# A macaron block on eight cores: earlier asking for weights, additions moved to VectorE, joint last columns and a new order of stages

## The chip, the cores and the metric

The kernel runs on eight cores of one Trainium2 chip, cores 0 to 3 on one die and 4 to 7 on the other. Each core takes one half of one batch and sends nothing to another. The metric is the device time of the slowest core, in microseconds, as the median of several executions.

## The reference

Input x has 4 batches of 1024 tokens of 256 numbers, all float32. The whole is a local-attention block at half weight, an ordinary causal attention, and the same local-attention block again with the same weights:

```python
x = x + 0.5 * ffn(layernorm(x))        # "ffn1"
x = x + attn(layernorm(x))             # "attn"
x = x + 0.5 * ffn(layernorm(x))        # "ffn2"

def ffn(x):                            # DEPTH = 2 layers, 8 heads of 64, INNER = 512, HID = 682
    for l in range(2):
        h = shift_token(x)             # the second half of the columns comes from the token before
        q, k, v = split(h @ wqkv[l])   # 256 -> 3 * 512
        q, k = l2norm(q) * q_scale, l2norm(k) * k_scale
        q, k = rotary_xpos(q, k)       # q * cos + rotate_half(q) * sin, scaled
        o = local_attention(q, k, v)   # 128 queries see 256 keys, the block before and their own
        x = x + o @ wo[l]              # 512 -> 256
        h = layernorm(shift_token(x)) * ln_g + ln_b
        a, g = split(h @ w1[l] + b1[l])    # 256 -> 2 * 682
        x = x + (a * gelu(g)) @ w2[l] + b2[l]
    return x
```

attn has 16 heads of 16, root-mean-square norms of q and k, rotary positions, a causal softmax over the 1024 tokens and an output product Wo.

## The kernel before

**Work.** A token tile is 128 tokens (P). `local_block` is called twice (ffn1 and ffn2), `attention_block` once between. In ffn1 a core computes 2 layers of 8 tiles, numbered n = 0 to 15; in ffn2 only the tiles that its half of the output needs: n = 0 to 5 in layer 0 (n = 0 gives keys and values only) and n = 6 to 10 in layer 1. The feed-forward goes by groups of up to two tiles (256 columns): 8 groups in ffn1, 6 in ffn2. A float32 product is made of three products of rounded numbers (high by high, high by low, low by high: L721, L722, L723). ScalarE (ACT) rounds the high part, VectorE (DVE) subtracts it to get the low part; each weight passes once through both (ACT L949, DVE L1091).

**Stages of a tile.** RT loads its rows of the rotation table and RS (POOL) scales them; X and XN are the first layernorm, in ffn1 only (XN is the normalisation, DVE L1086); H is the transposed, shifted input (hT: ACT L935, DVE L1052); A1 is the product with wqkv (L721 to L723, `qkv`), in which ACT squares q and k (L972), DVE sums the squares (L1110) and multiplies with cosine and sine (L1118, L1125); AN is POOL's chain, one projection after the other: scale (L1262), power -1/2 (L1264), the addition of the cosine and sine products `by_cos` and `by_sin` (L1267), and the product with the inverse norm (L1273) into qk_tok; A2 transposes q and k (L729) and splits them; S are the scores of four pairs of heads (L750, DVE L1142), M the maxima, C the transposed scores and exponentials, PV the product with v, D1 and D2 the output product, E1, EN and E2 the second layernorm; FA and FB are the feed-forward's chunks 0 to 3 and 4 to 5, F2 its second product.

**The chunks.** HID = 682 is 5 chunks of 128 columns (HF = 5) and one of 42 (HT). For each chunk m PE makes first g then a (12 matmuls in all), ACT the gelu of g (L1029), DVE (a + b) * gelu (L1190), ACT the high part (L1038), POOL the low part actT_lo (L1295). The products of the last chunk have 42 output rows each; F2 reads 43 rows of it (one is constant 1 and carries the bias b2).

**Order.** Each engine runs all of its instructions in one fixed order. It comes from a table, `SCHEDULES`, for each of the three parts: `turns` gives each tile a time, `stages` an offset to each stage, `weights` the times at which pieces of weights are cast and split (stage WS), `once` those of things done once. `whole_plan` sorts them; ties and closeness decide the order only. `attention_block` has its own stages (A1, A2, R, C, PV, D, Y, E1, E2 by pairs of tiles; W, SET and WO once). Two neighbouring parts overlap: their plans are merged by time.

**Weights.** A layer's weights come in 13 pieces: 4 of wqkv (128x768, 384 KB), 2 of wo, 4 of w1 (128x682), 2 of w2 and a tail. They pass through `staged`, which has SLOTS = 3 slots. SP asks for piece n (stage WD) just after piece n - 3 is split, and waits for that:

```python
if n >= SLOTS:
    sp.wait_ge(piece_split, splits + n - SLOTS + 1)
load_piece(n)
if n == 2 * KD - 1:
    load_tables()
```

SP's order at the start is: x of tile 0, three constants (the band masks and others), x of tiles 1 to 7, pieces 0 to 2, the scales, RT of tile 0, piece 3, eight small tables, piece 4 and so on. `keep_running` (stage item `extra` of a schedule) puts a given number of matmuls of constants in front of a stage, whose results nobody reads.

## Time and profile before

| what | before |
|---|---|
| median of three executions | 1112.88 us |
| lowest and highest of them | 1106.86 and 1151.46 us |
| the profiled execution, its own time | 1114.63 us |
| its span, slowest core (core 2) | 1112.8 us |
| spans of cores 0 to 7 | 1106.6, 1101.7, 1112.8, 1109.2, 1095.2, 1099.1, 1111.3, 1109.2 us |
| granted TensorE clock of cores 0 to 7 | 0.873, 0.880, 0.860, 0.863, 0.897, 0.896, 0.873, 0.874 |
| busy, PE / DVE / ACT / POOL | 888.2 / 654.8 / 545.3 / 444.4 us |
| the same as shares of the span | 80 / 59 / 49 / 40% |
| the three parts on the time line, roughly | ffn1 to 470 us, attn to 750, ffn2 to 1113 |

The profile shows one execution on its slowest core. The span is the time from the first to the last instruction on that core; the execution's own time is 1.8 us longer. PE's busy time includes overlap of matmuls only once. The granted clock is the share of full speed that TensorE was allowed, as a mean over the span.

### The profile page before, as it was taken

The numbers are of one execution on the slowest core, as the hardware profiler recorded it, in microseconds if no ns is written. First come the engines' busy times: TensorE is split into PE (matmuls) and PEld (weight loads), VectorE is DVE, ScalarE is ACT, GpSimd is POOL, SyncE is SP. The second block draws the span as 40 slices with busy tenths as digits, with TensorE's granted clock in tenths as the row PEclk, the third lists the DMA queues.
The fourth block names the chain that finished last, engine by engine and source line by source line (L and its number), as shares of the span: only waits on it lengthen the run. The fifth ranks groups of instructions, "written<-read, shape, count | busy, mean of one in ns | idle before, by whom it ended". The sixth has DMA issues, their size and how long they took to land. (4 is left out here: it accounts for less than half of the span.)

```text
span 1112.8 us, 16787 instructions; the slowest of 8 cores (1095.2 to 1112.8 us)
## 1 busy us (share of the span) xinstructions
PE 888.2 (80%) x5841; PEld 745.3 (67%) x5841; DVE 654.8 (59%) x1832; ACT 545.3 (49%) x986; POOL 444.4 (40%) x585
## 2 busy tenths in 40 slices
PE   1479987988988888667888897995588886788996
PEld 1368886978777888656555554554467785667996
DVE  4777746566767653677888774124776425666342
ACT  2454654556565654324365756652464533454442
POOL 4766643645546522534212000026743124754121
PEclk9768877899999999968689998996798977777787
DMA  7220001000020012001000014000111200100000
GB/s 157 64 54 8 8 8 54 8 8 8 12 63 14 3 39 61 5 1 48 1 1 1 2 33 86 1 1 1 30 47 39 52 11 12 48 20 4 5 11 20
DMA packets 46980, 29.18 MB, mean 26 GB/s; under 512 B 29854, under 2 KB 42288, under 8 KB 46896
## 3 DMA queue, kind: packets, MB, share of 16 engines
q1 hardware_dynamic: 46896, 28.10, 9.9%
q8 instruction: 48, 0.79, 0.3%
q14 instruction: 36, 0.29, 0.1%
HBM read 25.73 MB, written 0.66 MB: 24 GB/s over the span
## 5 line engine op out<-in xcount | busy, mean ns | idle before, releaser
L1295 POOL TENSOR_TENSOR ffn_actT_lo<-ffn_act,ffn_actT_hi 128x256 fp32r<-128x256 f32 (+1 forms) x84 | 57.8, 694 | 148.9 <-ACT ffn_actT_hi L1038 148.3
L721 PE MATMUL ffn_work_ps<-ffn_hnT_hi,ffn_w_hi 128*128 128x256 f32 (+1 forms) x336 | 101.3, 302 | 12.6 <-DVE ffn_kA L1052 5.3
L989 ACT ACTIVATE ffn_probs<-ffn_st_ps 128x512 f32<-128x512 f32 (+1 forms) x108 | 59.6, 558 | 101.6 <-PE ffn_st_ps L775 100.8
L2062 DVE CUSTOM_DVE_ANT_0 attn_s_ps<-attn_s_ps,attn_rough_mask 128x512 f32<-128x512 f32 (+3 forms) x160 | 91.3, 629 | 17.4 <-PE attn_s_ps L1717 17.3
L723 PE MATMUL ffn_work_ps<-ffn_hnT_hi,ffn_w_lo 128*128 128x256 f32 (+1 forms) x336 | 98.9, 295 | 0.0
L722 PE MATMUL ffn_work_ps<-ffn_hnT_lo,ffn_w_hi 128*128 128x256 f32 (+1 forms) x336 | 98.7, 294 | 0.0
L721 PE MATMUL ffn_work_ps<-ffn_wqkv_hi,ffn_hT_hi 128*128 128x512 f32 x160 | 77.5, 485 | 22.0 <-DVE ffn_hT_lo L1052 15.0
L1264 POOL TENSOR_TENSOR ffn_inv<-ffn_inv,minus_half 128x8 f32<-128x8 f32 x53 | 89.7, 1692 | 4.4
L1700 PE MATMUL attn_st_ps<-attn_qT,attn_kT 128*128 128x256 f32 x288 | 77.8, 354 | 12.7 <-ACT attn_qT L1942 7.3
L1190 DVE SCALAR_TENSOR_TENSOR ffn_act<-ffn_work_ps,ffn_b,ffn_act 128x256 f32<-128x256 f32 (+1 forms) x84 | 38.7, 463 | 76.7 <-PE ffn_work_ps L723 49.3
L789 PE MATMUL ffn_o_ps<-ffn_v,ffn_probs 128*128 128x65 f32 x416 | 83.3, 292 | 0.0
L774 PE MATMUL ffn_st_ps<-ffn_qA,ffn_kA 128*128 128x256 f32 (+1 forms) x216 | 83.2, 386 | 0.0
L750 PE MATMUL ffn_s_ps<-ffn_kA,ffn_qA 128*128 128x256 f32 (+1 forms) x208 | 51.0, 330 | 39.6 <-DVE ffn_top L1142 35.7
L1700 PEld LDWEIGHTS attn_st_ps<-attn_qT,attn_kT 128*128 128x128 f32 x288 | 53.7, 207 | 36.9 <-ACT attn_probs L1897 17.0
L1142 DVE CUSTOM_DVE_ANT_0 ffn_s_ps<-ffn_s_ps,band 128x256 f32<-128x256 f32 (+1 forms) x176 | 69.0, 433 | 15.4 <-PE ffn_s_ps L750 15.2
L1283 POOL CAST ffn_kB<-ffn_kA 64x512 fp32r<-64x512 f32 x54 | 32.8, 607 | 108.9 <-ACT ffn_kA L935 108.9
L721 PEld LDWEIGHTS ffn_work_ps<-ffn_hnT_hi,ffn_w_hi 128*128 128x128 f32 x336 | 65.1, 194 | 16.2 <-DVE ffn_kA L1052 6.2
L787 PE MATMUL ffn_o_ps<-ffn_v,ffn_probs 128*128 128x65 f32 x368 | 75.2, 289 | 0.0
L1897 ACT ACTIVATE attn_probs<-attn_st_ps 128x512 f32<-128x512 f32 x96 | 55.2, 596 | 35.9 <-PE attn_st_ps L1709 23.0
L722 PE MATMUL ffn_work_ps<-ffn_wqkv_lo,ffn_hT_hi 128*128 128x512 f32 x160 | 71.8, 449 | 0.0
L723 PE MATMUL ffn_work_ps<-ffn_wqkv_hi,ffn_hT_lo 128*128 128x512 f32 x160 | 70.7, 442 | 0.0
L772 PE MATMUL ffn_st_ps<-band_bf,ident_bf 128*128 128x256 bf16 (+1 forms) x192 | 57.7, 300 | 14.8 <-ACT ffn_qB L997 8.7
(210 smaller groups left out, 2731.0 us busy)
## 6 DMA issues: line engine op xcount, KB each, us to landing
ffn_staged<-in_L_ffn_wqkv SPq DMA_DIRECT2D x16, 384.0 KB, 5.7
ffn_staged<-in_L_ffn_w SPq DMA_DIRECT2D x16, 341.0 KB, 3.7
ffn_rot<-in_rope_local SPq DMA_DIRECT2D x27, 128.0 KB, 4.1
ffn_staged<-in_L_ffn_wo SPq DMA_DIRECT2D x8, 256.0 KB, 4.8
ffn_x_shift<-x_tile SPq DMA_DIRECT2D x26, 63.5 KB
ffn_staged<-in_L_ffn_w SPq DMA_DIRECT2D x4, 384.0 KB, 3.5
x_tile<-in_L_attn_x SPq DMA_DIRECT2D x8, 128.0 KB, 4.0
ffn_staged<-in_L_ffn_w SPq DMA_DIRECT2D x4, 256.0 KB, 4.7
```

Source lines behind the costliest of these rows:

```text
L721: eng.matmul(out, ahi, bhi, start=(k == 0), stop=False)
L722: eng.matmul(out, ahi, blo, start=False, stop=False)
L723: last = eng.matmul(out, alo, bhi, start=False, stop=(k == len(parts) - 1))
L774: eng.matmul(out3, kA[:, h, a, :], queries(qA, h), start=False, stop=False)
L787: eng.matmul(out[:, m, :], probs[:, (j - 1) % 2, h, P:2 * P], v1[:, of_v(j - 1), h, :], start=True, stop=False)
L789: last = eng.matmul(out[:, m, :], probs[:, j % 2, h, 0:P], v1[:, of_v(j), h, :], start=starts(j), stop=True)
L989: eng.activation(probs[:, n % 2, h:h2 + 1:h2 - h, mine], st.of(use)[:, :, mine], ACT.Exp).then_inc(st.freed(use), 1)
L1142: last = eng.tensor_tensor_reduce(rough, rough, band[:, keys], 1.0, MASKED, ALU.add, ALU.max, top[:, n % 2, h:h + 1])
L1264: chain.step(eng.tensor_tensor(inv[:, n % 2, mine], inv[:, n % 2, mine], c["minus_half"][:, mine], ALU.pow))
L1295: eng.tensor_tensor(actT_lo[0:rows, m, 0:width], act[0:rows, m % 2, 0:width], actT_hi[0:rows, m, 0:width].bitcast(F32), ALU.subtract)\
L1700: last = eng.matmul(bank[:, m * PT:(m + 1) * PT], kT[:, h // 2, j * P:(j + 1) * P], qT[:, h // 2, h % 2, n % 2, :], start=True, stop=not m ...
L2062: last = eng.tensor_tensor_reduce(keys, keys, mask, 1.0, MASKED, ALU.add, ALU.max, to)
```

## The change

- **Weights.** In the first layer of each of ffn1 and ffn2 all four wqkv pieces are asked for at once: piece 3 (`ALONE`) goes to the room of `by_cos` and `by_sin` (`room`), with a semaphore of its own; the pieces behind it share the three slots. In ffn1 SP's order becomes: x of tile 0, pieces 0 to 3, the constants, eight small tables, the scales, x of tiles 1 to 7, RT of tile 0, and so on.
- **Additions.** In the first two tiles of a layer (`dve_adds`) the addition of L1267 is done by DVE, right behind the sine products: 15 times in all (one for each projection of these tiles; ffn2's n = 0 has one).
- **Last columns.** The last 42 columns of g and of a lie in one block of 128 weight columns (g in rows 0 to 41 of the result, a in rows 64 to 105, zero or unused between), one product instead of two. w1 is kept 704 columns wide (`WIDE`) with a and g exchanged, and the w1 pieces of index 0 come by two DMAs. The gelu of the last chunk writes rows 64 to 105, DVE waits for it by a semaphore of its own, and F2 reads rows 64 to 106.
- **Order.** XN, M, C and one S of ffn1 are later and one E1 is earlier; in attn R of part 3, D, Y, E1 and E2 are later and SET is earlier; in ffn2 most stages are slightly earlier, the wo and w1 splits of the first layer later, and FB, PV and RT of one group or tile each are moved. `keep_running` gets 2 matmuls before attn's A1(1, 0) and 6 before ffn2's FB(0).
- **pad_T**, a small table of the attention, is loaded and cast in stage WO instead of W, from memory of its own.
- Some buffers have other addresses.

The diff, cut to its core:

```diff
+    UP = P // 2
+    WIDE = HF * P + UP
...
+    ALONE = 3
+
+    def slot_turn(n):
+        return n - (n > ALONE)
+
+    def piece_before(n):
+
+        turn = slot_turn(n) - SLOTS
+        return None if n == ALONE or turn < 0 else turn + (turn >= ALONE)
+
+    def dve_adds(n):
+
+        return n - max(m for m in range(n + 1) if starts(m)) < 2
...
-            at = next(k for k, x in enumerate(timed) if x[1] == ("WS", n - SLOTS)) + 1 if n >= SLOTS else n
+            held = piece_before(n)
+            at = n if held is None else next(k for k, x in enumerate(timed) if x[1] == ("WS", held)) + 1
...
-            room_of = staged[:, piece % SLOTS, :]
+            room_of = (room[:, :, :, :].rearrange("p a g n -> p (a g n)")[:, 0:SLOT] if piece == ALONE
+                       else staged[:, slot_turn(piece) % SLOTS, :])
...
-                cols = slice(i * HID, (i + 1) * HID)
-                return room_of[:, 0:HID], w1_hi[:, k, cols], w1_lo[:, k, cols]
+                cols = slice((1 - i) * WIDE, (2 - i) * WIDE)
+                return room_of[:, 0:WIDE], w1_hi[:, k, cols], w1_lo[:, k, cols]
...
-            off, n = (0 if x == "a" else HID) + m * P, min(P, HID - m * P)
-            col = 2 * HF + (x == "g") if m == HF else m + HF * (x == "g")
-            return off, n, col
+
+            off = (WIDE + UP if x == "a" else 0) + m * P
+            if m == HF:
+                return off, slice(UP, UP + HT) if x == "a" else slice(0, HT), 2 * HF + (x == "g")
+            return off, slice(0, P), m + HF * (x == "g")
+
+        def inner(m):
+
...
-                for n in of_layer_0 if x_0 is not None else []:
-                    load_x(n)
-                    if n == 0 and prelude:
-                        prelude.load(sp)
+                waiting = of_layer_0 if x_0 is not None else []
+                if waiting:
+                    load_x(waiting[0])
...
-                        load(arrived, room_of, of("w1", layer)[k * P:(k + 1) * P, i * HID:(i + 1) * HID])
+                        source, tail = of("w1", layer)[k * P:(k + 1) * P, i * HID:(i + 1) * HID], HF * P
+                        if i == 1:
+                            load(arrived, room_of[:, 0:HID], source)
+                        else:
+                            load(arrived, room_of[:, 0:HT], source[:, tail:HID])
+                            load(arrived, room_of[:, UP:WIDE], source[:, 0:tail])
...
-                    if at == SLOTS:
-
+                    if at == ALONE + 1:
                         load_scales()
+                        for m in waiting:
+                            load_x(m)
                     if stage == "WD":
-                        if n >= SLOTS:
-
-                            sp.wait_ge(piece_split, splits + n - SLOTS + 1)
+                        held = piece_before(n)
+                        if held is not None:
+                            sp.wait_ge(piece_split, splits + held + 1)
                         load_piece(n)
+                        if n == ALONE and prelude:
+                            prelude.load(sp)
                         if n == 2 * KD - 1:
                             load_tables()
                     if stage == "RT":
...
-                        for x in "ga":
-                            off, n, _ = chunk(x, m)
+                        for x in "ga" if m < HF else "a":
+                            off = chunk(x, m)[0] if m < HF else HF * P
                             bank = work.fill(eng, (x, f, m))
-                            product(bank[0:n, 0:width], [(w1_hi[:, k, off:off + n], w1_lo[:, k, off:off + n],
-                                                       hnT_hi[:, k, 0:width], hnT_lo[:, k, 0:width])
-                                                      for k in range(KD)]).then_inc(work_ready, 1)
+
+                            product(bank[:, 0:width], [(w1_hi[:, k, off:off + P], w1_lo[:, k, off:off + P],
+                                                        hnT_hi[:, k, 0:width], hnT_lo[:, k, 0:width])
...
-                            use = ("g", n, m)
+                            use = ("g" if m < HF else "a", n, m)
                             eng.wait_ge(work_ready, work.fills(use))
 
                             act_lo.wait(eng, (n, m - 2) if m >= 2 else (n - 1, KH + m - 2))
-                            eng.activation(act[0:rows, m % 2, 0:width], work.of(use)[0:rows, 0:width], ACT.Gelu,
-                                           bias=b1[0:rows, layer_of(groups[n][0]), col:col + 1]).then_inc(work.freed(use), 1)
+                            eng.activation(act[chunk("a", m)[1], m % 2, 0:width], work.of(use)[rows, 0:width], ACT.Gelu,
+                                           bias=b1[rows, layer_of(groups[n][0]), col:col + 1])\
+                               .then_inc(work.freed(use) if m < HF else gelu_sem, 1)
...
+                            if dve_adds(n):
+                                eng.wait_ge(work.freed(use), work.turn(use))
+                                eng.tensor_tensor(by_cos[:, g, :], by_cos[:, g, :], by_sin[:, g, :],
+                                                  ALU.add).then_inc(rope_sem, 1)
...
-                            eng.wait_ge(work.freed(("g", n, m)), work.turn(("g", n, m)))
+                            if m < HF:
+                                eng.wait_ge(work.freed(("g", n, m)), work.turn(("g", n, m)))
+                            else:
+                                eng.wait_ge(tail_gelu.semaphore, tail_gelu.value(n))
...
-                            eng.wait_ge(work.freed(("qkv", n, g)), work.turn(("qkv", n, g)))
-                            eng.tensor_tensor(by_cos[:, g, :], by_cos[:, g, :], by_sin[:, g, :],
-                                              ALU.add).then_inc(rope_sem, 1)
+                            if not dve_adds(n):
+                                eng.wait_ge(work.freed(("qkv", n, g)), work.turn(("qkv", n, g)))
+                                eng.tensor_tensor(by_cos[:, g, :], by_cos[:, g, :], by_sin[:, g, :],
+                                                  ALU.add).then_inc(rope_sem, 1)
...
@@ -1341,9 +1394,9 @@
     "ffn1": {
         "from": 0.000, "pace": 1.000,
         "stages": [
-            ("X", -1.225), ("XN", -0.888), ("RT", 0.006), ("H", 0.593), ("RS", 0.796), ("A1", 1.093),
-            ("AN", 1.617), ("A2", 1.917), ("S", 2.342, 0), ("S", 2.498, 1), ("S", 2.583, 2), ("S", 2.887, 3),
-            ("M", 3.007), ("C", 4.376), ("PV", 4.802), ("D1", 5.195), ("D2", 5.530), ("E1", 6.029),
+            ("X", -1.225), ("XN", -0.476), ("RT", 0.006), ("H", 0.593), ("RS", 0.796), ("A1", 1.093),
+            ("AN", 1.617), ("A2", 1.917), ("S", 2.342, 0), ("S", 2.498, 1), ("S", 2.592, 2), ("S", 2.887, 3),
+            ("M", 3.074), ("C", 4.394), ("PV", 4.802), ("D1", 5.195), ("D2", 5.530), ("E1", 6.029),
...
+        "moved": [
+            (-0.335, "E1", 3)],
+        "extra": [
+],
...
-            ("PV", 4.849, 3), ("R", 5.189, 2), ("R", 5.320, 3), ("D", 5.540), ("Y", 6.187), ("E1", 6.438),
-            ("E2", 6.791)],
+            ("PV", 4.849, 3), ("R", 5.189, 2), ("R", 5.492, 3), ("D", 5.796), ("Y", 6.443), ("E1", 6.694),
+            ("E2", 7.047)],
         "once": [
-            ("ONCE", -1.269), ("W", 0.264), ("SET", 1.822), ("WO", 3.792)],
+            ("ONCE", -1.269), ("W", 0.264), ("SET", 1.640), ("WO", 3.792)],
...
+        "extra": [
+            (2, "A1", 1, 0)],
...
-            ("S", 3.109, 0), ("S", 3.267, 1), ("S", 3.492, 2), ("S", 3.692, 3), ("M", 3.898), ("C", 5.260),
-            ("PV", 5.654), ("D1", 5.977), ("D2", 6.525), ("E1", 6.949), ("EN", 7.042), ("E2", 7.571),
-            ("FA", 7.755), ("FB", 8.262), ("F2", 9.051)],
+            ("S", 3.109, 0), ("S", 3.207, 1), ("S", 3.432, 2), ("S", 3.632, 3), ("M", 3.838), ("C", 5.200),
+            ("PV", 5.594), ("D1", 5.903), ("D2", 6.461), ("E1", 6.889), ("EN", 6.982), ("E2", 7.508),
+            ("FA", 7.693), ("FB", 8.238), ("F2", 8.991)],
         "weights": [
-            ("qkv", -0.200, 0.000), ("o", 5.014, 3.488), ("1", 5.557, 3.854), ("2", 6.900, 6.163)],
+            ("qkv", -0.200, 0.000), ("o", 5.529, 3.488), ("1", 5.749, 3.854), ("2", 6.900, 6.163)],
         "turns": [
             1.934, 2.997, 3.985, 5.028, 6.030, 7.027, 11.830, 12.867, 13.860, 14.921, 15.958],
...
+        "moved": [
+            (0.172, "FB", 2), (-0.059, "PV", 1), (0.215, "RT", 2)],
...
+            (6, "FB", 0)],
...
-                load_once(tables_in, pad_T_in, pads["pad_T"].rearrange("m p q -> p m q"))
...
+                        load_once(pad_in, pad_T_in[:, :, :], pads["pad_T"].rearrange("m p q -> p m q"))
...
-                        eng.tensor_copy(pad_T[:, :, :], pad_T_in).then_inc(w_tab, 1)
+                    if stage == "WO":
+                        eng.wait_ge(pad_in, 16)
+                        eng.tensor_copy(pad_T[:, :, :], pad_T_in[:, :, :]).then_inc(w_tab, 1)
```

## Rows read from the trace of the kernel before

**Rows 1.** Span and granted clock of each core (core, us, clock)

```profile
core 2: 1112.8 us, clock 0.860
...
core 4: 1095.2 us, clock 0.897
```
**Rows 2.** Windows of core 2: busy us of each engine (instructions), PEclk, DMA

```profile
100.00:200.00 100.00, 88.00 (x539) 78.62 (x539) 62.19 (x173) 51.21 (x89) 48.33 (x67) 0.78 0.08 22
...
200.00:300.00 100.00, 90.30 (x648) 80.48 (x647) 61.10 (x180) 56.59 (x103) 55.10 (x73) 0.97 0.04 9
```
**Rows 3.** Waits of PE by releaser: us in total, times, longest

```profile
PE ffn_work_ps L729 <- POOL ffn_qk_tok L1273: 34.0, 7, 10.0
```
**Rows 4.** Timeline of SP's queue, ACT, DVE, PE, 13 to 59: start, us, [idle before<-releaser]

```profile
13.52 1.82 ACT L949 ACTIVATE ffn_wqkv_hi<-ffn_staged 128x768 fp32r<-128x768 f32 x2 [0.40 <-DMA ffn_staged<-in_L_ffn_wqkv]
...
14.13 0.34 SPq L641 DMA_DIRECT2D ffn_staged<-in_L_ffn_wqkv  x1
...
18.15 0.84 ACT L949 ACTIVATE ffn_wqkv_hi<-ffn_staged 128x768 fp32r<-128x768 f32 x1 [2.82 <-DMA ffn_staged<-in_L_ffn_wqkv]
...
19.90 2.83 DVE L1086 TENSOR_SCALAR x_tile<-x_tile,ffn_x_mv,ffn_x_rstd 128x256 f32<-128x256 f32 x1
...
23.21 0.77 PE L721 MATMUL ffn_work_ps<-ffn_wqkv_hi,ffn_hT_hi 128*128 128x512 f32 x1 [15.01 <-DVE ffn_hT_lo L1052]
...
38.09 0.77 ACT L949 ACTIVATE ffn_w_hi<-ffn_staged 128x682 fp32r<-128x682 f32 x1 [6.03 <-DMA ffn_staged<-in_L_ffn_w]
...
58.48 0.78 PE L721 MATMUL ffn_work_ps<-ffn_wqkv_hi,ffn_hT_hi 128*128 128x512 f32 x1
```
**Rows 5.** Timeline of POOL and PE, ffn2's second tile

```profile
769.47 1.26 POOL L1267 TENSOR_TENSOR ffn_room<-ffn_room 128x512 f32<-128x512 f32 x1
...
770.87 1.04 POOL L1273 TENSOR_TENSOR ffn_qk_tok<-ffn_room,ffn_inv 128x512 f32<-128x512 f32 x1
...
772.01 1.94 PE L729 MATMUL ffn_work_ps<-ident,ffn_qk_tok 128*128 128x128 f32 x8 [8.72 <-POOL ffn_qk_tok L1273]
```
**Rows 6.** Timeline, POOL beside DVE with two SBUF inputs

```profile
53.12 2.00 POOL L1267 TENSOR_TENSOR ffn_room<-ffn_room 128x512 f32<-128x512 f32 x1
...
955.07 1.33 DVE L1091 TENSOR_TENSOR ffn_wo_lo<-ffn_staged,ffn_wo_hi 128x512 fp32r<-128x512 f32 x2 [0.49 <-ACT ffn_wo_hi L949]
...
955.05 1.67 POOL L1264 TENSOR_TENSOR ffn_inv<-ffn_inv,minus_half 128x8 f32<-128x8 f32 x1
```
**Rows 7.** Timeline of PE, ffn2's first tile and its second layer

```profile
755.39 1.94 PE L729 MATMUL ffn_work_ps<-ident,ffn_qk_tok 128*128 128x128 f32 x8 [3.77 <-issue]
...
933.90 1.94 PE L729 MATMUL ffn_work_ps<-ident,ffn_qk_tok 128*128 128x128 f32 x8 [7.28 <-POOL ffn_qk_tok L1273]
```
**Rows 8.** Matmuls of the 42 last columns: group of one kind, ends of two series

```profile
L721 PE MATMUL ffn_work_ps<-ffn_hnT_hi,ffn_w_hi 128*42 128x256 f32 x48 | 14.9, 310 | 3.9 <-DVE ffn_kA L1052 3.6 <-ACT ffn_qB L997 0.4
...
454.48 0.28 PE L721 MATMUL ffn_work_ps<-ffn_hnT_hi,ffn_w_hi 128*42 128x256 f32 x1
...
455.75 0.29 PE L723 MATMUL ffn_work_ps<-ffn_hnT_hi,ffn_w_lo 128*42 128x256 f32 x1
...
911.66 0.41 PE L721 MATMUL ffn_work_ps<-ffn_hnT_hi,ffn_w_hi 128*42 128x256 f32 x1
...
914.01 0.31 PE L723 MATMUL ffn_work_ps<-ffn_hnT_hi,ffn_w_lo 128*42 128x256 f32 x1
```
**Rows 9.** Timeline of POOL and PE, the last group's chunks

```profile
1094.78 0.73 POOL L1295 TENSOR_TENSOR ffn_actT_lo<-ffn_act,ffn_actT_hi 128x256 fp32r<-128x256 f32 x1 [0.95 <-ACT ffn_actT_hi L1038]
...
1101.34 0.39 PE L721 MATMUL ffn_work_ps<-ffn_w_hi,ffn_actT_hi 128*128 128x256 f32 x1 [1.97 <-POOL ffn_actT_lo L1295]
```
**Rows 10.** Timeline of ACT and PE around the fourth piece in ffn2

```profile
681.32 0.84 ACT L949 ACTIVATE ffn_wqkv_hi<-ffn_staged 128x768 fp32r<-128x768 f32 x1 [3.10 <-DMA ffn_staged<-in_L_ffn_wqkv]
...
684.10 1.22 PE L1700 MATMUL attn_st_ps<-attn_qT,attn_kT 128*128 128x256 f32 x4 [6.54 <-ACT attn_qT L1942]
```
**Rows 11.** Timeline of POOL, the cast of pad_T

```profile
445.61 0.82 POOL L2136 CAST attn_pad_T<-attn_v_next 128x768 bf16<-128x768 f32 x1
```

89 lines of the change are left out of this document (45 added, 44 removed).

## The prediction

> **What bounds the kernel now.** I read the clocks of the cores first, because they say how far a time can be trusted to an edit: core 2 sets the span at a granted clock of 0.860, core 4 is 17.6 us shorter at 0.897 [rows 1]. The work of the eight is the same, so 0.037 of clock goes with 17.6 us, about 4.8 us for each 0.01. Then the table of engines: TensorE (PE) is busy 80% of the span, the others 59, 49 and 40%. So PE is the bound in most stretches, and what is left, some 225 us, is its idle time. The windows tell where it is the bound: between 200 and 300 us it is busy 90.3 of 100 [rows 2], and there only PE work that is taken away shortens anything. Last the waits of PE. The largest that this change aims at is the transposition of q and k (L729) on POOL's last product (L1273), 34.0 us in only 7 waits [rows 3]: those 7 are the starts of layers, where no earlier tile's work can fill PE. The first wait of all is 15.0 us, for hT_lo [rows 4].
>
> **The start.** Today three wqkv pieces are asked for, and the fourth goes out only at 14.13, when the first has been split and its slot is free; ACT then sits 2.82 us for it and casts it at 18.15. Behind it on DVE stands the normalisation of x (L1086), 2.83 us for 256 columns, most of which it must have been held, then hT_lo, and PE starts at 23.21 [rows 4]. After the change the fourth piece rides with the first three into the still empty room of the rope products. The second piece landed 1.25 us behind the first (the cast at 13.52 had waited for it 0.40), and the second and third cast end at 15.34; the fourth is cast by some 16.6 and split near 18. XN is moved behind the first H, so the 2.83 us come after hT_lo instead of before. I put the first A1 at 19.7: -3.5 us. Bounds: 0, if the constants, which now come behind 1.5 MB of weights, or x1 and the rotation of tile 0, which go behind all eight small tables, become the last to arrive; -5.2, if PE starts right behind the split at 18. SP's queue is the thing to count here: a DMA takes it 0.34 us at 14.13 and not less elsewhere, so x1 to x7 wait behind 3 constants, 8 tables and 2 scales. They cost nothing as long as tile 1's transposition, today far behind PE's start, has its x by then. The next stop is the first w1 piece, whose cast waits for its DMA until 38.09 [rows 4]; it is asked for about as much earlier as the slots come free, so most of the 3.5 us should survive.
>
> **VectorE adds.** In the first two tiles of a layer POOL's chain per projection is scale, power, add (L1267), product (L1273). In ffn2's second tile the second projection's add starts at 769.47 and its product at 770.87, and PE gets the operand at 772.01 after 8.72 us of idling [rows 5]. The add takes POOL 1.26 us, 1.40 with the gap behind it. Taken by DVE it lies beside the power: there both sin products are done long before the power ends. DVE pays some 0.67 us each, by its nearest rows with two SBUF inputs of 128x512, the splits at 955.07 [rows 6]. Tile 1 has two projections in a row on POOL, so -2.5 (two times 1.40 less 0.3 for DVE's own next reduce, which comes later by the add); tile 0 has only k, -1.4, out of the 3.77 us at 755.39 [rows 7]. Layer 0 of ffn2: -3.9. In layer 1 of ffn2 PE waits 7.28 us at 933.90 [rows 7] for the same chain, but work of the layer before shares both engines (POOL serves an edge tile's statistics in front of it, and a feed-forward chunk queues behind the new adds on DVE): half of 2 x 2.8, -2.8. In ffn1's first two tiles the same chain stands behind PE's start; the weights' casts and splits limit those tiles too, so I take half of a full 2 x 2.5 less a share, -2.0. In ffn1's second layer PE is busy with the layer before, and DVE gets 2.6 us more to do: +0.5. Sum -8.2, bounds 0 and -13.
>
> At this point a row speaks for caution. A POOL add beside DVE's splits of two SBUF inputs took 2.00 us at 53.12 instead of 1.27; yet at 955.05 a power took its ordinary 1.67 while DVE ran two splits in 1.33 beside it [rows 6]. By the second pair the new adds pass beside the power undisturbed, by the first one of the two engines is held. The Trainium skill, "SBUF — State Buffer", section "Who interferes with whom", sides with the first: a DVE instruction with two SBUF inputs and a GpSimd instruction that reads SBUF exclude each other, whichever starts later waiting for the whole of the other. By that rule the add would stand behind a power, and the sum would be some 4 us smaller; the pair at 955.05 doesn't agree with it, the pair at 53.12 does.
>
> **Joint last columns.** The last 42 columns of g and of a become one product of 128 columns: 6 matmuls fewer in each of 14 groups, 84 in all. What one costs is the distance from start to start, not its length, since they overlap: from 454.48 to 455.75 eleven steps are 0.115 each (length 0.28), from 911.66 to 914.01 they are 0.214 each (length 0.41). The mean length of all 48 of one kind is 310 ns [rows 8], a fifth of the way from 0.285 to 0.41, so the mean distance is about 0.135 and 84 of them are 11.3 us. Not all of it comes through. At the end of a group the last chunk goes gelu, product, cast, and POOL's actT_lo, and POOL is spaced 1.68 us a chunk (0.73 busy, 0.95 idle) while PE needs 12 x 0.135 = 1.6. At the very end PE waits 1.97 us for that chain [rows 9]: the joint product frees the g half at the time of today's, the a half 0.8 us sooner, of which POOL, still busy with the chunk before, lets through 0.3. So bounds -4.2 (14 x 0.3) and -11.3; in ffn1 the next stage's products lie between, so I take the middle, -7.7. The new wait of DVE for tail_gelu is no new order: the gelu came first before, too. The wider w1 splits (704 for 682 columns) are 3% longer each: nothing.
>
> **The fourth piece in ffn2.** ACT waits 3.10 us for it at 681.32, and PE 6.54 us at 684.10, since ACT's q of the attention stands behind that cast [rows 10]. Asked for with the others it is there: -3.1; 0 if the wait ahead of it was for a slot that the attention still holds. In ffn1's second layer the piece still waits for a slot, and PE's wait there stays.
>
> **The rest.** Eight more filling matmuls: 8 x 0.115 to 0.214, +1.0 to +1.7; +1.0, since PE stands at both places. pad_T's cast, 0.82 us of POOL [rows 11], leaves a crowded stretch for one where POOL has nothing due; its user comes some 45 us later, and without that cover it would cost the 0.8 and its DMA. SET's code is moved, not POOL's order, so its blocking memset stays. In the attention R, D, Y, E1 and E2 go later by about a quarter of a stage, behind ffn2's casts; in ffn2 most stages go 0.06 earlier. M later in ffn1 gives PE something between the scores. No row prices a new order; the nearest are single waits of PE, as that of 3.77 us [rows 7], one gained or lost, so -4 to +4, and I take 0.
>
> **Sum.** -3.5 - 8.2 - 7.7 - 3.1 + 1.0 = -21.5. The profiled execution took 1114.6 (span 1112.8), so 1093.1; it lies 1.7 above the median of the three, so against the median 1091.4. I say 1092.
>
> **Rivals.**
> 1. The chain of chunks hides the joint columns (-4.2 instead of -7.7), and the start only moves its wait, to x1, the rotation or the first w1 piece (-1 instead of -3.5), with half the adds' gain lost (-4): 1103. For it: ACT's 38.09 row and POOL's 0.95 us of idling per chunk, against it PE's 90% in ffn1. Milder mixtures lie at 1097 to 1103. Chance 0.27.
> 2. The two engines exclude each other as at 53.12: the adds give 4 us less, 1096. Chance 0.12.
> 3. The other side: the clock. Between 100 and 200 us PE runs at 0.78 and does 539 instructions in 88.0 busy us, between 200 and 300 at 0.97 it does 648 in 90.3 [rows 2]. The clock rises near 190, behind the dense end of ffn1's first layer. If the new order and the thinner column work keep PE at the lower level through 200 to 300, its 90 us become 90 x 0.97 / 0.78 = 112: 22 us, the whole gain, and 1113; through 300 to 400 too, 1135. It decides once more than some 100 us of the full-clock stretch fall back. Against it: the change closes gaps. Chance 0.08, half of it slower than before by over 2%.
> 4. Everything comes through at its better bound, and fewer gaps warm the clock by 0.01: 1080. Chance 0.10.
> 5. The forecast, 1086 to 1097: 0.43.
>
> **How the numbers follow.** 2% of 1112.9 is 22.3 us, about what a measurement tells from no change; the line is 1090.6, just below my forecast. Faster by over 2%: two fifths of case 5, all of case 4 and a little of the mixtures, 0.33. Slower by over 2%: half of case 3, 0.04. Within: 0.63. The range leaves out the far end of case 4, the worst of case 1 and case 3: 1080 to 1108.
>
> **What would show it.** PE's first L721 at 19 to 20 instead of 23.21, the third tile's at 53 instead of 58.48 [rows 4]. No L1267 rows at the starts of layers, a DVE row of 0.67 to 0.7 in its place, and PE's waits on L1273 down from 34 us to some 24. No 128*42 rows. ACT's DMA wait near 681 gone. Wrong if the first A1 starts no earlier than 22, if DVE's adds take over 1.5 us, if PE's waits on actT_lo or on act grow by what the columns save, or if the clock between 200 and 400 is below 0.95.

## The result and the profile after

| | before | after |
|---|---|---|
| median of six executions | 1113.56 us | 1140.93 us |
| lowest and highest | 1106.86, 1151.46 | 1124.77, 1163.67 |
| ratio, 95% interval | | 1.0212 [1.0145, 1.0279] |
| profiled execution: own time, span | 1114.63, 1112.8 | 1138.1, 1136.0 |
| busy PE / DVE / ACT / POOL | 888.2 / 654.8 / 545.3 / 444.4 | 911.8 / 666.9 / 550.6 / 425.6 |

The change made the kernel about 2% slower; the forecast was 1092 with a range to 1108. The ratio compares fast executions: in some executions of either kernel the cores of one die have a lower clock than the others and the time is longer, and the profiled execution of after is such a slow one. The page of after: the header, the engines, and the granted clock in 40 slices.

```profile
span 1136.0 us, 16647 instructions; the slowest of 8 cores (1099.8 to 1136.0 us)
PE 911.8 (80%) x5765; PEld 767.1 (68%) x5765; DVE 666.9 (59%) x1849; ACT 550.6 (48%) x988; POOL 425.6 (37%) x570
PEclk9768886989989999869689998987677766777787
```

PE has 76 instructions fewer (84 less 8) and is busy longer: the clock is lower. By core, where [rows 1] stand for before:

```profile
core 0: 1136.0 us, clock 0.825
...
core 7: 1099.8 us, clock 0.895
```

Core 0 shares with core 1 a low clock from 791 us on, so rows of after are read on core 7, of the die with the higher clock, and set beside core 4 of before (0.897, 1095.2 us). At these two like clocks after is 4.6 us longer (1099.8 for 1095.2); the other cores of after lose more.

**The start.** Core 7's timeline, where [rows 4] stand for before:

```profile
9.97 0.84 ACT L992 ACTIVATE ffn_wqkv_hi<-ffn_room 128x768 fp32r<-128x768 f32 x1
...
13.44 3.29 SPq L660 DMA_DIRECT2D x_tile<-in_L_attn_x  x7
...
16.66 0.43 DVE L1125 BATCH_NORM_STATS2 ffn_x_bn<-x_tile 128x6 f32<-128x256 f32 x1 [3.88 <-DMA x_tile<-in_L_attn_x]
17.22 2.66 DVE L1135 TENSOR_TENSOR ffn_wqkv_lo<-ffn_staged,ffn_wqkv_hi 128x768 fp32r<-128x768 f32 x3
20.99 0.42 DVE L1096 TENSOR_TENSOR ffn_hT_lo<-ffn_work_ps,ffn_hT_hi 128x256 fp32r<-128x256 f32 x1
21.55 0.76 PE L764 MATMUL ffn_work_ps<-ffn_wqkv_hi,ffn_hT_hi 128*128 128x512 f32 x1 [7.82 <-DVE ffn_hT_lo L1096]
```

The fourth piece is cast at 9.97 instead of 18.15, over 8 us earlier. But SP asks for x of tiles 1 to 7 only at 13.44, behind constants, tables and scales, and DVE stands 3.88 us before the statistics of x1 (5.3 to 7.8 us on the other cores). They are not urgent. The three splits and hT_lo that PE wants are behind them on the same queue. The start differs between cores, so one core does not show it. Core 7, the earliest of before too, has this there:

```profile
20.11 0.77 PE L721 MATMUL ffn_work_ps<-ffn_wqkv_hi,ffn_hT_hi 128*128 128x512 f32 x1 [11.30 <-DVE ffn_hT_lo L1052]
```

PE's first product with wqkv on all eight cores of one profiled execution each (the last three kernels are experiments below):

| | cores 0 to 7, us | mean |
|---|---|---|
| before | 20.7, 22.4, 23.2, 21.1, 21.6, 23.0, 20.7, 20.1 | 21.6 |
| after | 24.8, 24.1, 23.9, 24.5, 25.7, 23.2, 25.1, 21.6 | 24.1 |
| old_order | 25.8, 25.2, 27.1, 24.5, 25.0, 24.6, 27.3, 23.2 | 25.3 |
| x_first | 18.7, 19.0, 19.5, 18.2, 18.5, 18.2, 18.6, 18.6 | 18.7 |
| old_x_first | 19.1, 17.8, 18.6, 17.9, 18.6, 17.9, 18.2, 18.2 | 18.3 |

PE starts 2.5 us later than before in the mean, and earlier on no core.

**The additions.** The group of DVE's new adds, and PE's waits for q and k ([rows 3] of before: 34.0 us in 7):

```profile
L1174 DVE TENSOR_TENSOR ffn_room<-ffn_room 128x512 f32<-128x512 f32 x15 | 10.4, 692 | 0.5
...
PE ffn_work_ps L772 <- POOL ffn_qk_tok L1326: 24.5, 9, 6.9
```

692 ns each, as forecast, and the wait is 9.5 us smaller. The page gives POOL's power a mean of 1694 ns, against 1692 before.

**ffn2's fourth piece.** PE's wait there, 6.54 us before [rows 10], is 3.32:

```profile
679.66 1.19 PE L1753 MATMUL attn_st_ps<-attn_qT,attn_kT 128*128 128x256 f32 x4 [3.32 <-issue]
```

**Two new waits.** First ffn1 near 320 us. After, core 7:

```profile
319.40 0.79 ACT L992 ACTIVATE ffn_w_hi<-ffn_staged 128x704 fp32r<-128x704 f32 x1 [2.74 <-DMA ffn_staged<-in_L_ffn_w]
320.21 1.01 ACT L1040 ACTIVATE ffn_qB<-ffn_work_ps 8x1024 fp32r<-8x1024 f32 x1
321.32 0.55 PE L764 MATMUL ffn_work_ps<-ffn_w_hi,ffn_actT_hi 128*128 128x256 f32 x1 [4.32 <-DVE ffn_w_lo L1135]
```

and before, core 4:

```profile
322.26 1.01 ACT L997 ACTIVATE ffn_qB<-ffn_work_ps 8x1024 fp32r<-8x1024 f32 x1
326.65 0.77 ACT L949 ACTIVATE ffn_w_hi<-ffn_staged 128x682 fp32r<-128x682 f32 x1 [1.91 <-DMA ffn_staged<-in_L_ffn_w]
327.96 0.39 PE L721 MATMUL ffn_work_ps<-ffn_w_hi,ffn_actT_hi 128*128 128x256 f32 x1 [1.63 <-ACT ffn_v L964]
```

M is now later than the cast of the fourth w1 piece. ACT waits 2.74 us for that piece's DMA with M's work (qB) behind it, and PE waits 4.32 us instead of 1.63. Then the end of ffn2's first second-layer tiles. After, core 7:

```profile
1012.94 0.29 DVE L1213 BATCH_NORM_STATS2 ffn_bn<-x_tile 128x6 f32<-128x128 f32 x1 [2.88 <-DMA ffn_x_shift<-x_tile]
1013.10 1.01 ACT L1040 ACTIVATE ffn_qB<-ffn_work_ps 8x1024 fp32r<-8x1024 f32 x1
1013.70 0.69 DVE L1096 TENSOR_TENSOR ffn_qB<-ffn_work_ps,ffn_qA 64x512 fp32r<-64x512 f32 x1
...
1014.17 0.40 PE L815 MATMUL ffn_st_ps<-band_bf,ident_bf 128*128 128x256 bf16 x1 [3.33 <-ACT ffn_qB L1040]
```

and before, core 5:

```profile
1012.34 0.69 DVE L1052 TENSOR_TENSOR ffn_qB<-ffn_work_ps,ffn_qA 64x512 fp32r<-64x512 f32 x1 [0.60 <-ACT ffn_qA L935]
...
1013.78 0.50 PE L750 MATMUL ffn_s_ps<-ffn_kA,ffn_qA 128*128 128x256 f32 x2 [1.26 <-DVE ffn_kA L1052]
...
1014.78 1.01 ACT L997 ACTIVATE ffn_qB<-ffn_work_ps 8x1024 fp32r<-8x1024 f32 x1
...
1015.85 0.28 PE L772 MATMUL ffn_st_ps<-band_bf,ident_bf 128*128 128x256 bf16 x1 [1.57 <-ACT ffn_qB L997]
...
1016.11 0.29 DVE L1164 BATCH_NORM_STATS2 ffn_bn<-x_tile 128x6 f32<-128x128 f32 x1 [0.55 <-issue]
```

PE waits for ACT's cast of qB, and ACT has this cast behind its six of q and k of tile 10, which run back to back in both kernels: from PE's transposition of q and k (A2 of tile 10) to this matmul (C of tile 8) it is 5.44 us in both. What changed is what PE does in between. By turn and offset a score, S(10, 0), was due at 15.958 + 3.109 = 19.067, ahead of C(8) at 13.860 + 5.260 = 19.120, and split the wait in two, 1.26 and 1.57. With the new offset C(8) is at 19.060, ahead of the score, and meets the whole wait, 3.33 us. On DVE two more have changed places: A2(10) is due at 15.958 + 2.770 = 18.728, and E1(6) was at 11.830 + 6.949 = 18.779; with 6.889 it is at 18.719, so the statistics, which wait 2.88 us for a shift by DMA, stand in front of DVE's part of q and k of tile 10. PE's 3.33 us do not depend on that, since it waits for ACT; it shows where the score is in front again, in experiment 6.

**The clock.** Behind the wait near 320 us it falls. Windows 335 to 345 us: after core 0, then after with M put back (the run m_back below), core 0. Columns as in [rows 2].

```profile
335.00:345.00 10.00, 7.84 (x33) 7.26 (x33) 5.02 (x10) 3.38 (x5) 5.67 (x6) 0.50 0.28 77
```

```profile
335.00:345.00 10.00, 7.87 (x68) 7.33 (x67) 5.96 (x23) 4.57 (x8) 6.81 (x9) 1.00 0.02 6
```

The busy time is the same and the instructions are half as many: 0.50 is the lower level, 1.2 GHz, and 1.00 the upper. PE's share of busy time hides this; the count of instructions shows it. Core 7 of after has the same right behind its wait:

```profile
321.00:331.00 10.00, 9.68 (x44) 8.77 (x44) 4.67 (x11) 1.88 (x5) 7.38 (x8) 0.54 0.05 13
```

In the last third cores 2 to 7 have stretches at the lower level of at most some 16 us, while cores 0 and 1, which set the time of this execution, stand at 0.81 or below nearly throughout from 791 us on.

### The profile page after: what moved, and what is told of

Its sections match the earlier page's. It is cut to its first block and busy times, and to the rows that moved or that the text cites. A ratio compares the mean times of both kernels' runs of the same rounds, so it can differ in the third digit from the quotient of the medians.

```text
span 1136.0 us, 16647 instructions; the slowest of 8 cores (1099.8 to 1136.0 us)
## 1 busy us (share of the span) xinstructions
PE 911.8 (80%) x5765; PEld 767.1 (68%) x5765; DVE 666.9 (59%) x1849; ACT 550.6 (48%) x988; POOL 425.6 (37%) x570
## 5 line engine op out<-in xcount | busy, mean ns | idle before, releaser
L764 PE MATMUL ffn_work_ps<-ffn_hnT_hi,ffn_w_hi 128*128 128x256 f32 (+1 forms) x308 | 94.5, 307 | 8.0 <-DVE ffn_kA L1096 3.0
L764 PE MATMUL ffn_work_ps<-ffn_wqkv_hi,ffn_hT_hi 128*128 128x512 f32 x160 | 80.1, 501 | 23.6 <-DVE ffn_kA L1096 12.3
L765 PE MATMUL ffn_work_ps<-ffn_hnT_lo,ffn_w_hi 128*128 128x256 f32 (+1 forms) x308 | 92.4, 300 | 0.0
L766 PE MATMUL ffn_work_ps<-ffn_hnT_hi,ffn_w_lo 128*128 128x256 f32 (+1 forms) x308 | 92.4, 300 | 0.0
L1316 POOL TENSOR_TENSOR ffn_inv<-ffn_inv,minus_half 128x8 f32<-128x8 f32 x53 | 89.8, 1694 | 4.4
L832 PE MATMUL ffn_o_ps<-ffn_v,ffn_probs 128*128 128x65 f32 x416 | 85.4, 298 | 0.0
L830 PE MATMUL ffn_o_ps<-ffn_v,ffn_probs 128*128 128x65 f32 x368 | 77.2, 295 | 0.0
L765 PE MATMUL ffn_work_ps<-ffn_wqkv_lo,ffn_hT_hi 128*128 128x512 f32 x160 | 74.2, 464 | 0.0
L766 PE MATMUL ffn_work_ps<-ffn_wqkv_hi,ffn_hT_lo 128*128 128x512 f32 x160 | 73.6, 460 | 0.0
L793 PEld LDWEIGHTS ffn_s_ps<-ffn_kA,ffn_qA 128*128 128x128 f32 x208 | 37.5, 220 | 48.3 <-issue 37.8
```

Of the source, the lines that this page charges most:

```text
L764: eng.matmul(out, ahi, bhi, start=(k == 0), stop=False)
L765: eng.matmul(out, ahi, blo, start=False, stop=False)
L766: last = eng.matmul(out, alo, bhi, start=False, stop=(k == len(parts) - 1))
L793: last = eng.matmul(out, qA[:, h, i % RQ, :], keys, start=True, stop=True)
L830: eng.matmul(out[:, m, :], probs[:, (j - 1) % 2, h, P:2 * P], v1[:, of_v(j - 1), h, :], start=True, stop=False)
L832: last = eng.matmul(out[:, m, :], probs[:, j % 2, h, 0:P], v1[:, of_v(j), h, :], start=starts(j), stop=True)
```

## The experiments

A ratio is against the kernel before, on the same chip at the same time. The runs fall into groups taken on five chips, and after was not run again in them, so where two ratios of different groups are set against each other (with 1.0212 always), the difference is less sure than either. Where the order table alone is edited, only its lines are shown.

**1. The order taken back, and the order alone.** old_order is after with this in all three parts (its `moved` and `extra` empty too); order_only is before with the opposite edit.

```diff
-SCHEDULES = { ...offsets of after... }
+SCHEDULES = { ...offsets of before... }
```

> The changed kernel with the order of stages of before in all three parts (and without the eight extra matmuls); the other edits stay. Theory A, the new order is what costs: the queries' cast qB stands ahead of the w1 casts again, PE's waits of 4.3 us at F2 near 321 and of about 3 us ahead of the transposed scores near 886 and 1014 fall to about 1.6, and the mean time lies at or under the kernel before, 1090 to 1112. Theory B, the joint columns and the additions bring the cost (or the clock that they let fall): it stays slower than before, 1125 to 1140. Theory C, only the chip's clock differs from run to run: about 1125 with cores of the same clock equal to before.

> The kernel before with the new order of stages alone. Theory A: slower than before by 1 to 3%, 1120 to 1145, with the waits behind the w1 casts in it. Theory B: within 0.5% of before, 1108 to 1118. Theory C: no change at equal clock.

Measured: old_order 0.9954 [0.9937, 0.9972], order_only 1.0246 [1.0222, 1.0271]. The whole loss is in the order and its few added matmuls, by two routes: 1.0212 / 0.9954 = 1.026, some 28 us, and order_only by itself; the rest of the change is worth half a per cent, about 5 us. In order_only the slowest core is on average 27 us longer than before's (1132.2 for 1105.5) and the median core 15 us: the cores no longer agree.

**2. x1 to x7 ahead of the tables**, in after and in old_order:

```diff
 if n == ALONE and prelude:
     prelude.load(sp)
+if n == ALONE:
+    for m in waiting: load_x(m)
...
-    for m in waiting: load_x(m)      # behind load_scales()
```

> The changed kernel with x of tiles 1 to 7 asked for behind the constants and ahead of the eight tables. If the start's gain was lost to VectorE's statistics of x1 (which stand in front of the splits of wqkv and waited 3.88 us for their DMA), the first product with wqkv starts near 18 instead of 21.5 and the time falls by 3 to 4 us against the changed kernel. If the constants or the rotation of tile 0 are last, it starts at 20 or later and nothing changes.

> The changed kernel with the order of stages of before and, besides, x of tiles 1 to 7 asked for ahead of the tables. The old order alone gave 0.9954 of before. If the start's gain adds to it: first wqkv product near 18 and 3 to 4 us less, ratio near 0.991 to 0.993. If a new wait takes it (DMA of the first w1 piece, or the clock): 0.995.

Measured: 1.0136 [1.0075, 1.0198], and 0.9929 [0.9903, 0.9954] with the old order. In x_first, core 1, the waits for x1 are gone, and PE starts 5.4 us earlier than in after in the mean of the cores (18.7 for 24.1):

```profile
14.11 0.42 DVE L1126 BATCH_NORM_STATS2 ffn_x_bn<-x_tile 128x6 f32<-128x256 f32 x1
...
19.00 0.77 PE L765 MATMUL ffn_work_ps<-ffn_wqkv_hi,ffn_hT_hi 128*128 128x512 f32 x1 [3.85 <-DVE ffn_hT_lo L1097]
```

That x1 held the start is shown. What the start is worth at the end is not: with the old order it comes 7.0 us earlier (25.3 to 18.3), and the ratio falls by 0.0025, about 2.8 us, with intervals that touch. In after 5.4 us at the start went with some 8 us of the time, more than they are, between two groups of runs.

**3. M of ffn1 back**, in after:

```diff
-("M", 3.074), ("C", 4.394) ... ("S", 2.592, 2)
+("M", 3.007), ("C", 4.376) ... ("S", 2.583, 2)
```

> The changed kernel with M, C and the third S of ffn1 back at the offsets of before, all else as changed. Theory A: PE's wait of 4.3 us near 321 falls to about 1.6, the half-clock stretch behind it (on all cores at 335 to 345) goes, and the first feed-forward block ends 6 to 9 us earlier. Theory B: less than 2 us.

Measured: 1.0118 [1.0078, 1.0158]. The 4.32 us wait is down to 1.3 (core 0) and 1.15 (core 7), and the window above is at the upper level. C and one score go back with M here, so the three are not told apart. Together they cost some 0.9% within the new order, 10 us, between two groups of runs with some 0.2 to 1.7% as the interval; M's longer wait is 2.7 us of it (4.32 less 1.63). The lower level behind the wait is shown by the windows; what it costs at the end is not, as the next experiment tells.

**4. The order part by part**, each before with one part's table of after:

> The kernel before with the new order in ffn1 alone. The whole new order cost 2.5% of before. If M behind the w1 casts (ACT waits for their DMA with the queries' cast behind it) carries it: PE's wait near 325 is 4 us, the first feed-forward block ends 1 to 2 us later than before although its first 300 us gain some 4 us, and the time is 5 to 12 us above before. If the cost sits in the attention and ffn2: within 3 us of before.

> The kernel before with the new order in the attention alone (R of the last part, D, Y, E1, E2 later; SET earlier; two extra matmuls). If the late D and Y cost: the last normalised tile of the attention comes 4 to 8 us later than before, and the time is 5 to 15 us above before. If not: within 3 us.

> The kernel before with the new order in ffn2 alone (most stages 0.06 earlier, splits of wo and w1 later, FB and RT moved, six extra matmuls). If the later w1 splits stand in front of the queries' casts as in ffn1: waits of PE of 3 us ahead of transposed scores near 880 and 1012, and 5 to 12 us above before, with the time lost after 800. If not: within 3 us.

Measured: ffn1 0.9976 [0.9947, 1.0004], attn 1.0008 [0.9984, 1.0031], ffn2 1.0170 [1.0110, 1.0229]. Their product is 1.0154, short of the 1.0246 of all three. ffn1's order alone costs nothing, although it has the same wait near 320 us on all cores (4.2 to 4.35 us) and the lower level for 10 us behind it. Core 4 of order_ffn1, and its window:

```profile
323.43 0.55 PE L721 MATMUL ffn_work_ps<-ffn_w_hi,ffn_actT_hi 128*128 128x256 f32 x1 [4.24 <-DVE ffn_w_lo L1091]
...
324.00:334.00 10.00, 10.00 (x43) 9.01 (x43) 4.56 (x10) 1.45 (x3) 7.98 (x8) 0.50 0.03 6
```

So that wait with the low stretch behind it is not by itself the loss, unless other places of ffn1's order gained as much, of which best2 below gives no sign. ffn2's order is bad by itself, some 19 us for an expected 5 to 12. Two of its cores are apart:

```profile
core 5: 1126.7 us, clock 0.876
core 6: 1107.1 us, clock 0.892
core 7: 1124.6 us, clock 0.877
```

Window 1025 to 1065 of cores 5 and 3 of order_ffn2:

```profile
1025.00:1065.00 40.00, 35.41 (x170) 33.35 (x168) 14.06 (x44) 16.10 (x32) 6.05 (x13) 0.53 0.01 4
...
1025.00:1065.00 40.00, 37.93 (x332) 36.96 (x333) 15.93 (x54) 19.95 (x42) 6.05 (x13) 1.00 0.03 9
```

Cores 5 and 7 run some 38 us at the lower level, PE some nine tenths busy (core 7: 37.23 of 40 us, at 0.53 too), and in that window they do 170 and 185 matmuls for core 3's 332; these two cores are the slowest of the eight. All eight have the wait of 3.3 us just before, core 3 too (core 5):

```profile
1028.60 0.39 PE L772 MATMUL ffn_st_ps<-band_bf,ident_bf 128*128 128x256 bf16 x1 [3.33 <-ACT ffn_qB L997]
```

Such a stretch, of 34 to 38 us, also stands on cores 1, 3 and 6 of order_only, 4 and 5 of m_back and 1 of x_first, and on no core of before, old_order, old_x_first, order_ffn1 or order_attn. It stands on none of the profiled execution of after either, whose slowest cores lose at 0.81 and below from 791 us on: that order_only and after lose nearly the same says nothing of a common way. The slowest of eight cores sets the time, so a stretch counts in full when one core has it.

**5. M of ffn2**: put early alone in before, and put back in order_ffn2.

```diff
-("M", 3.898)
+("M", 3.838)     # m_ffn2_only; order_ffn2_m_back has the opposite edit
```

> The kernel before with one number changed: M of ffn2 at 3.838 instead of 3.898, so that PE and ACT come to M of a tile ahead of A1 of the tile after next, instead of behind it. Theory M: this alone is most of what ffn2's new order costs (1.7% of before): PE waits 4 us for a bank ahead of one A1 near 808 where it was 1.1, half-clock stretches of 14 us instead of 7 stand there, and the time is 1.2 to 2% above before. Theory W: the later splits of wo and w1 (or the moved FB, or the extra matmuls) cost it, and this stays within 0.4% of before.

> The kernel before with the new order in ffn2, but M back at 3.898. Theory M: within 0.4% of before, no stretch of 38 us at half clock behind 1020 on any core. Theory W: 1 to 2% above before, as with the whole of ffn2's order.

Measured: 1.0083 [1.0063, 1.0102] and 1.0044 [1.0029, 1.0059] (order_ffn2: 1.0170). In these rows it is M(2) and A1(4): A1(4) is due at 6.030 + 1.844 = 7.874, and M(2) was at 3.985 + 3.898 = 7.883; with 3.838 it is at 7.823, ahead. The same holds for M of tiles 1, 3 and 6 and A1 two tiles on. PE then finds M's inputs not ready with A1's work behind. PE's waits and ACT's cast in m_ffn2_only, core 4 (cores 2 to 5 of before have no wait of PE above 1.9 us between 798 and 819):

```profile
804.70 0.77 PE L750 MATMUL ffn_s_ps<-ffn_kA,ffn_qA 128*128 128x256 f32 x2 [2.91 <-DVE ffn_top L1142]
...
812.05 0.77 ACT L949 ACTIVATE ffn_w_hi<-ffn_staged 128x682 fp32r<-128x682 f32 x1 [3.48 <-DMA ffn_staged<-in_L_ffn_w]
...
814.56 0.38 PE L729 MATMUL ffn_work_ps<-ident,ffn_top 128*8 128x128 f32 x1 [3.74 <-DVE ffn_top L1142]
```

and in before, core 4:

```profile
804.74 0.78 PE L721 MATMUL ffn_work_ps<-ffn_wqkv_hi,ffn_hT_hi 128*128 128x512 f32 x1
...
806.59 0.77 ACT L949 ACTIVATE ffn_w_hi<-ffn_staged 128x682 fp32r<-128x682 f32 x1 [3.58 <-DMA ffn_staged<-in_L_ffn_w]
...
812.03 0.27 PE L729 MATMUL ffn_work_ps<-ident,ffn_top 128*8 128x128 f32 x1
```

ACT's wait for a w1 piece is there in both. DVE's maxima (ffn_top) stand behind the split of that piece; before, A1 filled PE's time under it, and with M ahead of A1 nothing does.

It shows in the clock from 800 to 815, against core 4 of before:

```profile
800.00:815.00 15.00, 6.45 (x31) 5.30 (x32) 11.12 (x28) 6.66 (x14) 7.89 (x8) 0.60 0.44 125
```

```profile
800.00:815.00 15.00, 11.13 (x49) 8.61 (x47) 12.13 (x27) 9.92 (x17) 7.01 (x11) 0.77 0.32 100
```

The median core loses it too (1109.5 for 1101.4 us). One number of the table moved by 0.06 costs 9 us; 1.2 to 2% were expected of it if M was most of the loss, so it is about half.

order_ffn2_m_back holds E1(6) and the score S(10, 0) in their new places. All its eight cores have a wait of 4.26 to 4.27 us before C(8), and none has the long low stretch. Core 5:

```profile
1025.03 0.28 PE L772 MATMUL ffn_st_ps<-band_bf,ident_bf 128*128 128x256 bf16 x1 [4.27 <-ACT ffn_qB L997]
```

**6. The wait at 1027 alone**, order_ffn2 with one score a little earlier:

```diff
-"moved": [..., (0.215, "RT", 2)],
+"moved": [..., (0.215, "RT", 2), (-0.020, "S", 10, 0)],
```

> The kernel before with the new order of ffn2, but the first scores of its last tile, S(10, 0), back in front of C(8), as before (in the new order they stand behind it). If the long stretch at half clock from 1020 hangs on PE's one wait of 3.3 us ahead of C(8), which nothing fills any more: the wait splits into two of under 2 us, no core has the stretch of 38 us, and the ratio falls from 1.017 to 1.007 to 1.010, as for M alone. If it hangs on M's place or on the amount of gaps before it: the stretches of 38 us stay and the ratio is 1.014 to 1.020.

Measured: 1.0089 [1.0058, 1.0119]. The time came as expected and the 38 us are gone, but not for the reason given: the wait did not split into two small ones, as in before. It is one of 4.23 to 4.27 us on all eight cores, in front of the score, because DVE's kA is late behind the statistics that wait for the shift (core 2):

```profile
1029.07 0.80 PE L750 MATMUL ffn_s_ps<-ffn_kA,ffn_qA 128*128 128x256 f32 x2 [4.26 <-DVE ffn_kA L1052]
...
1025.00:1065.00 40.00, 34.05 (x267) 32.39 (x268) 16.85 (x55) 19.94 (x40) 6.52 (x15) 0.87 0.02 5
```

Here and in order_ffn2_m_back a longer wait was not followed by the long low stretch, so the length of the wait does not decide. What of the 9 us between the two runs (1.0170 to 1.0089) is chance of the clock and what is the place of the score is not told apart.

**7. The rest of the change, split.** old_no_adds is old_order with `dve_adds` false; adds_only is before with the adds moved; joint_only is before with joint columns, with the wider w1 pieces that come by two DMAs, pad_T later and some other buffer addresses; ws_only is before with ffn2's later splits.

```diff
+if dve_adds(n):                               # adds_only, DVE behind the sine products
+    eng.tensor_tensor(by_cos[:, g, :], by_cos[:, g, :], by_sin[:, g, :], ALU.add)...
...
-("o", 5.014, 3.488), ("1", 5.557, 3.854)      # ws_only
+("o", 5.529, 3.488), ("1", 5.749, 3.854)
```

> The changed kernel with the order of before and without the additions on VectorE (POOL makes all of them again). With them the ratio to before was 0.9954. If the additions are worth what was forecast for ffn2 (6 us, some 0.55%), it goes to 1.000 to 1.003, and PE's waits on the product with the inverse norm are back at 7 to 9 us in ffn2. If VectorE and POOL exclude each other, so that the additions gain little: 0.995 to 0.998.

> The kernel before with the additions of the first two tiles of a layer on VectorE, nothing else. Forecast for them: -8.2 us, 0.9926; from the pair with the old order, 0.990. If VectorE and POOL exclude each other: 0.996 to 0.998. If only the slowest core's clock made the pair differ: 0.994 to 0.998.

> The kernel before with the joint last columns (and pad_T loaded later), none of the other edits. Forecast for them: -7.7 us, 0.993. If the chain of chunks hides them: 0.996 to 0.999. If they make it slower, as the old order without additions hints (1.0056): 1.001 to 1.006, with longer waits for actT_lo (the last chunk's gelu and product now start together) or a lower clock where PE has less to do.

> The kernel before with the splits of wo and w1 in ffn2's first layer at their new times, nothing else. With M back, the new order of ffn2 is 1.0044. If the later splits make the rest (VectorE does them in front of what A1 of tile 4 waits for, 2.7 us at 815): 1.003 to 1.006. If the earlier S and C or the extra matmuls make it: 0.999 to 1.001.

Measured: old_no_adds 1.0056 [1.0022, 1.0090], where the change less adds and order was expected to gain, adds_only 0.9901 [0.9877, 0.9926], joint_only 1.0042 [1.0015, 1.0070], ws_only 0.9997 [0.9973, 1.0020]. The adds are worth 1% by both routes (0.9954 / 1.0056 = 0.990), 11 us. The joint columns save PE 6 us of busy time, and the kernel is not faster but up to 0.7% slower; pad_T and the pieces in two DMAs are in that number, and no run separates them. The waits for the last low part in joint_only (core 4), and in ws_only (core 3), which has the old columns:

```profile
PE ffn_work_ps L760 <- POOL ffn_actT_lo L1344: 8.6, 4, 2.6
```

```profile
PE ffn_work_ps L721 <- POOL ffn_actT_lo L1295: 6.2, 4, 2.0
```

PE comes earlier to the chain of gelu, product, cast and low part, and waits for it longer: 2.4 us. The four-piece start with joint columns (old_no_adds) against joint columns alone: 1.0056 to 1.0042, nothing gained.

**8. Better versions.** best1 is x_first with M of ffn2 and tile 11's M of ffn1 put back; best2 has ffn1's new order with that M and the old order elsewhere; best3 is before with the adds, the four pieces, x first and that order of ffn1, without joint columns.

```diff
-"moved": [(-0.335, "E1", 3)],
+"moved": [(-0.335, "E1", 3), (-0.080, "M", 11)],     # ffn1, in all three
```

> The changed kernel with three mends: x of tiles 1 to 7 ahead of the tables, M of ffn2 back at 3.898, and M of ffn1's twelfth tile (n = 11) ahead of the casts of w1 (whose DMA it waited for). If these three hold all of the cost: the start's 3.5 us, ffn1's new order (4 to 5 us by tile 8) and the rest add to the old order's gain, ratio to before 0.985 to 0.990. If the attention's or ffn2's other moves cost as well: 0.995 to 1.005.

> The changed kernel with the old order in the attention and in ffn2, ffn1's new order with M of its twelfth tile ahead of the casts of w1, and x of tiles 1 to 7 ahead of the tables. The old order with x ahead was 0.9929. If ffn1's new order keeps the 3 to 5 us that it has by the third feed-forward group: 0.988 to 0.990, the fastest of all. If they go to the slowest core's clock or to the next part's fixed wait for its normalised tiles: 0.992 to 0.994.

> The kernel before with the additions on VectorE, all four first wqkv pieces asked for ahead with x of tiles 1 to 7 ahead of the tables, and ffn1's new order with M of its twelfth tile ahead of the casts of w1; no joint columns, the attention and ffn2 in the old order. If the joint columns cost as alone: 0.985 to 0.990, clearly under 0.9919. If they are free beside the other edits: 0.991 to 0.994.

Measured: 1.0002 [0.9992, 1.0011], 0.9919 [0.9894, 0.9945] and 0.9875 [0.9854, 0.9896], 1092.89 us. best1 was expected at 0.985 to 0.990 if the three causes were all; they are not. best2 is no better than old_x_first (0.9929), so ffn1's new order with M(11) back neither gains nor loses. The last is faster than both kernels, by less than 2%. Its PE starts between 18.1 and 19.7, and its cores lie between 1085.6 and 1094.4 us at clocks of 0.894 to 0.909.

## Why the prediction was wrong

- **The start (-3.5, bounds 0 and -5.2).** The sign was wrong: PE started 2.5 us later in the mean of the cores (24.1 for 21.6), outside both bounds and by the prediction's own sign of being wrong ("no earlier than 22"). The cause is one that the bounds named: x1, behind tables and scales. The wrong sentence is that x1 to x7 "cost nothing as long as tile 1's transposition ... has its x by then". It asked when PE needs x1, not what DVE holds back while it waits for it. With x first PE starts at 18.7 in the mean, near the place forecast (19.7). That a start of 3.5 us comes through to the end is not borne out either: 7.0 us gave about 2.8.
- **The adds (-8.2, bounds 0 and -13).** Right in sign, mechanism and nearly in size: -11. 692 ns for the 0.67 us forecast, PE's waits down to 24.5 us for the 24 forecast. Rival 2, by which an add stands behind the power, is not borne out: the adds took 691 to 694 ns also where a power had begun before them. One power that began 0.04 us behind an add, on core 0 at 34.52, took 2.19 us for its usual 1.67, but powers of 1.94 and 2.12 us stand on core 2 of before too, without such adds. The rule of the Trainium skill, "SBUF — State Buffer", section "Who interferes with whom", by which the two engines exclude each other and the later one waits, doesn't agree with the adds' 692 ns beside a power; with the one power of 2.19 us it would.
- **Joint columns (-7.7, bounds -4.2 and -11.3).** The measured +0.4% [0.15, 0.70], some +5 us, is outside the bounds. The product is gone, but the chain behind it has its own pace, as rival 1 had it; that the term could be above zero was not allowed for. How much of it is the chain, the other order of g and a, the pieces in two DMAs and pad_T is open.
- **The fourth piece in ffn2 (-3.1).** PE's wait fell by 3.2 us [rows 10]. Whether it lasts to the end was not run by itself; together with the start it gave nothing measurable in old_no_adds.
- **"No row prices a new order ... so -4 to +4, and I take 0".** This is the step that failed: order_only measured +27 us, with the eight extra matmuls in it. The term was bounded by single waits of PE. What it left out is what an item that changes places uncovers: behind it on an in-order queue others wait with it, and the gap that it filled is empty. Such exchanges are in the rows above: M of ffn1 behind the w1 casts; M ahead of A1 in ffn2, where A1 had filled PE's time; C(8) ahead of S(10, 0), where the score had split a wait; E1(6) ahead of A2(10) on DVE. M of ffn2 is isolated in both directions (+9 us alone, 1.0170 to 1.0044 taken out). M of ffn1 was put back only together with C and a score, and its wait costs nothing in order_ffn1. The last two stand in order_ffn2_m_back, which is at 1.0044, so with the rest of ffn2's order but the old M they cost some 5 us.
- **Rival 3, the clock, on the other side (0.08).** It named the right resource and the wrong place and price. Between 200 and 300 us the clock held: 1.00 on core 7. From 300 to 400 it was 0.91 on seven of after's cores and 0.93 on the other, for 0.95 to 1.00 before. But order_ffn1 has 0.90 to 0.91 there and loses nothing. In ffn2 it fell in several kernels for 34 to 38 us, on some cores only. Core 7 of after:

```profile
200.00:300.00 100.00, 86.07 (x622) 75.92 (x621) 64.88 (x181) 57.69 (x107) 53.10 (x71) 1.00 0.06 16
300.00:400.00 100.00, 84.86 (x570) 74.83 (x569) 60.43 (x161) 55.99 (x99) 45.08 (x60) 0.91 0.06 17
```

Against 300 to 400 of core 4 before, 0.98 and 627 instructions, PE does 57 fewer in about the same busy time; some 10 of them are matmuls that the joint columns save.

**Put together**, with the sizes measured in separate runs: adds -11, joint columns +5, start and fourth piece +1, order and extra matmuls +27, in all +22, or 1.020 for the measured 1.0212.

**What stays open.** Why the stretch of 34 to 38 us falls to one, two or three of eight cores with the same program, and with it how the slowest core's 27 us divide between the waits and the clock. Why the three parts alone give 1.0154 and together 1.0246; the intervals leave room for chance in part of it. Which of M, C and the score m_back gains by. And how much of after's own loss is the 0.81 of its cores 0 and 1, which one profile shows.
